# A recurrent block with a sorted mixture of experts: reordered SyncE arms, two places for sorted sums, one step of the sort on GpSimd

### Which function is being tuned?

```
xn = layernorm(x)
s = x1 + corrected @ W_le + b_le          # x1 = filtered xn
topk_idx, topk_w = route(xn)              # 8 of 64 experts
coef = zeros(T, 64).at[t, topk_idx].add(topk_w)
g = einsum('th,ehi->tei', xn, Wg); u = einsum('th,ehi->tei', xn, Wu)
moe_out = einsum('tei,eih->th', silu(g) * u * coef[:, :, None], Wd)
shared = silu(xn @ SWg) * (xn @ SWu) @ SWd
out = x + s * silu(moe_out + shared)
```

### Which lines change?

VectorE now runs the third unit of the first pass before it finishes the positions, and GpSimd computes the product of levels and jumps for it. The sorted sums get two places (`yr[0]`, `yr[1]`, alternating by segment) with a semaphore each. On SyncE: the arm of a segment's last pair stands first in the branch, the other arm holds one plain loop instead of unrolled ones; the later weights of a lead stand apart as `odd_weights`, and one more set of weights (`fourth`) is loaded ahead of the segments; the stores of segment coefficients and the last load of sorted rows come earlier (`stored_ahead`); one load of coefficients for the second pass moves from segment 1 to the end. At the end GpSimd finishes four blocks instead of three, and PE adds the scattered sums itself for two blocks instead of five; VectorE adds them for the others.

```diff
-        yr = flat[:, 2 * ST * XW:2 * ST * XW + SEG]
+        yr = [flat[:, at:at + SEG] for at in (2 * ST * XW, 2 * ST * XW + SEG + BLK)]
...
-        END_BANKS = (misc, u_bank(0), u_bank(1), u_bank(2), u_bank(3), g_bank)
+        END_BANKS = (g_bank, u_bank(0), u_bank(1), u_bank(2), u_bank(3), misc)
...
-        STATIC = (6, 4, 2, 2)
+        STATIC = (6, 4, 1, 1)
-        HERE = 3
-        STORES = (0, 3, 1, 4, 2, 5, 6, 7)
+        BY_POOL = 4
+        BY_PE = 6
+        STORES = (0, 1, 4, 2, 5, 6, 3, 7)
... (SyncE)
+            fourth = experts_at(more + (PA + 1))
+            sp.wait_ge(gu_l_ready, 4)
+            load_gate_up(fourth, 1)
...
             def coefs_looped(s, i, u, n):
-                sp.wait_ge(sgc_ready, n - (3 - u + not_pool(s, 2)))
+                sp.wait_ge(h_ready, n - (3 - u))
...
             def static_lead(s, i):
                 n = unit_of(s, i)
-                lead(sorted_pairs[2 * i + 1], sorted_pairs[2 * i], n, lambda u: coefs(s, i, u, n))
+                if i > 1 or s > 0 and i > 0:
+                    odd_weights(sorted_pairs[2 * i + 1], n)
+                lead(sorted_pairs[2 * i], n, lambda u: coefs(s, i, u, n))
             def static_trail(s, i, behind):
...
-                if s == 1 and i == 0:
-                    load_rows(3)
-                    coefs_of_use(n_uses_1 + 1)
+                if s == 0 and i == 1:
+                    stored_ahead()
+                if s > 0 and i == 0 and s + 2 < NS:
+                    store_coefs(s + 2)
...
             def rest(s, i):
-                with sp.If(doubles[s] > i + 1):
+                with sp.If(doubles[s] < i + 2):
+                    static_trail(s, i, 0)
+                with sp.Else():
                     if i + 1 < STATIC[s]:
                         static_trail(s, i, 2 * i + 2)
                         static_lead(s, i + 1)
                         rest(s, i + 1)
                     else:
-                        later_doubles(sp, first[s], doubles[s], lambda n, k: looped(s, n, k), i + 1)
+                        if i == 0 and s > 0 and s + 2 < NS:
+                            store_coefs(s + 2)
+                        with sp.Fori(i + 1, 14) as k:
+                            with sp.If(k < doubles[s]):
+                                looped(s, sp.snap(k * 4 + first[s], min_val=N1 + 8, max_val=N1 + 4 * 80), k)
                         n = first[s + 1] - 4
                         trail(...)
-                with sp.Else():
-                    static_trail(s, i, 0)
+            def stored_ahead():
+                store_coefs(2)
+                load_rows(3)
...
             for s in range(1, NS):
-                sp.wait_ge(coef_s_out, 32 * (s + 1))
+                if s > 1:
+                    odd_weights(sorted_pairs[1], first[s])
+                sp.wait_ge(coef_s_out[s], 32)
                 static_lead(s, 0)
-                if s + 1 < NS:
-                    store_coefs(s + 1)
                 rest(s, 0)
...
-            coefs_of_use(n_uses_1 + 2)
+            for a in range(n_uses_1 + 1, n_uses_1 + 3):
+                coefs_of_use(a)
... (VectorE, the sort)
-            then(dve.tensor_tensor(jump[:, :], starts[:, 1:n_g], starts[:, 0:LV], ALU.subtract))
-            then(dve.tensor_tensor(picked, reach[:, :, 0:LV], jump[:, :].unsqueeze(1).to_broadcast([P, NT, LV]),
-                                   ALU.mult))
+            dve.tensor_tensor(jump[:, :], starts[:, 1:n_g], starts[:, 0:LV], ALU.subtract).then_inc(jump_ready, 1)
+            first_pass(2)
+            dve.wait_ge(picked_ready, 1)
             then(dve.tensor_reduce(pos_f[:, :], picked, AX.X, ALU.add))
             dve.tensor_tensor(pos[:, :], pos_f[:, :], behind[:, :], ALU.add).then_inc(pos_ready, 1)
-            first_pass(2)
... (VectorE, the sorted sums and the end)
-                if s > 0:
-                    dve.wait_ge(yr_out[b], 64 * s)
-                dve.tensor_copy(yr[:, b * BLK:(b + 1) * BLK], misc).then_inc(yr_ready[b], 1)
+                if s > 1:
+                    dve.wait_ge(yr_out[s % 2][b], 64 * (s // 2))
+                dve.tensor_copy(yr[s % 2][:, b * BLK:(b + 1) * BLK], misc).then_inc(yr_ready[b], 1)
...
+            add_moe(3)
             add_sums(NS - 1, 0)
-            scale(3)
+            add_moe(4)
             add_sums(NS - 1, 1)
-            for k in range(HERE + 1, NB):
+            add_moe(5)
+            for k in range(BY_POOL, NB):
                 scale(k)
-                add_input(k - 1)
-            add_input(NB - 1)
+                add_input(k)
... (GpSimd)
             for n in range(2, 4):
                 first_pass(n)
+            pool.wait_ge(jump_ready, 1)
+            pool.tensor_tensor(picked, reach[:, :, 0:LV], jump[:, :].unsqueeze(1).to_broadcast([P, NT, LV]),
+                               ALU.mult).then_inc(picked_ready, 1)
             low_a(2, 2)
             pool.wait_ge(pos_ready, 1)
```

More of the change, by code:

```diff
@@ L322, in recurrent_block_kernel @@
         totals_ready = sem("totals_ready")
+        jump_ready = sem("jump_ready")
+        picked_ready = sem("picked_ready")
         pos_ready = sem("pos_ready")
@@ L329, in recurrent_block_kernel @@
         coef_s_ready = sem("coef_s_ready")
-        coef_s_out = sem("coef_s_out")
+        coef_s_out = [sem(f"coef_s_out{s}") for s in range(NS)]
         xs_h_ready = sem("xs_h_ready")
@@ L356, in recurrent_block_kernel @@
         yr_ready = [sem(f"yr_ready{b}") for b in range(2)]
-        yr_out = [sem(f"yr_out{b}") for b in range(2)]
+        yr_out = [[sem(f"yr_out{i}{b}") for b in range(2)] for i in range(2)]
         moe_in = [sem(f"moe_in{s}") for s in range(NS)]
@@ L598, in store_coefs @@
                                  coef_s[s % 2][a * NE:(a + 1) * NE, :].rearrange("r (i p) -> r i p", p=P)
-                                 ).then_inc(coef_s_out, 16)
+                                 ).then_inc(coef_s_out[s], 16)
             def experts_at(k):
@@ L604, in experts_at @@
                         for m in range(PAIR)]
-            third = experts_at((doubles[0] + 16) // 18 * 2 + PA)
+            more = (doubles[0] + 16) // 18 * 2
+            third = experts_at(more + PA)
             sp.wait_ge(gu_l_ready, 2)
             load_gate_up(third, 0)
+            fourth = experts_at(more + (PA + 1))
+            sp.wait_ge(gu_l_ready, 4)
+            load_gate_up(fourth, 1)
             for a in range(n_uses_1 - 2, n_uses_1):
@@ L619, in _ @@
             load_row_coefs(2)
-            sp.wait_ge(coef_s_out, 32)
+            sp.wait_ge(coef_s_out[0], 32)
             for u in range(4):
@@ L635, in coefs_looped, with odd_weights, lead @@
             def coefs_looped(s, i, u, n):
-                sp.wait_ge(sgc_ready, n - (3 - u + not_pool(s, 2)))
+                sp.wait_ge(h_ready, n - (3 - u))
                 load_s_coefs(s, i * 2 + u // 2, u)
-            def lead(odd, even, n, coefs_of):
+            def odd_weights(odd, n):
                 sp.wait_ge(gu_l_ready, n - N1)
                 load_gate_up(odd, 1)
+            def lead(even, n, coefs_of):
                 coefs_of(0)
@@ L674, in looped @@
                       lambda u: coefs_looped(s, i - 1, u, before))
-                lead(experts_at(i * 2 + (PA + 1)), experts_at(i * 2 + PA), n, lambda u: coefs_looped(s, i, u, n))
+                odd_weights(experts_at(i * 2 + (PA + 1)), n)
+                lead(experts_at(i * 2 + PA), n, lambda u: coefs_looped(s, i, u, n))
             def rest(s, i):
-                with sp.If(doubles[s] > i + 1):
+                with sp.If(doubles[s] < i + 2):
+                    static_trail(s, i, 0)
+                with sp.Else():
                     if i + 1 < STATIC[s]:
@@ L694, in _ @@
                 rest(0, 1)
+                odd_weights(sorted_pairs[1], first[1])
+            with sp.Else():
+                stored_ahead()
             for s in range(1, NS):
-                sp.wait_ge(coef_s_out, 32 * (s + 1))
+                if s > 1:
+                    odd_weights(sorted_pairs[1], first[s])
+                sp.wait_ge(coef_s_out[s], 32)
                 static_lead(s, 0)
-                if s + 1 < NS:
-                    store_coefs(s + 1)
                 rest(s, 0)
@@ L716, in store @@
             def store(k):
-                if k < HERE:
+                if k < BY_POOL:
                     sp.wait_ge(pool_res_ready, k + 1)
                 else:
-                    sp.wait_ge(res_ready, k - HERE + 1)
+                    sp.wait_ge(res_ready, k - BY_POOL + 1)
                 sp.dma_start(out_rows[:, block_columns(k)], gt[k]).then_inc(res_out, 16)
@@ L724, in _ @@
                 later_b_coefs(p)
-            for b in range(2):
-                sp.wait_ge(yr_out[b], 16 * NT // 2)
+            for i in range(2):
+                for b in range(2):
+                    sp.wait_ge(yr_out[i][b], 16 * NT // 4)
             for k in range(NB):
@@ L949, in to_bank @@
                 i = AT_END.index(what)
```

(26 more changed lines are left out.)

### Where does the old version spend its time?

One profiled execution on the slowest core, in us unless ns is written; L12 is line 12 of the kernel. 1 busy time (PEld: TensorE's weight loads), 2 busy tenths in 40 slices (PEclk: granted clock), 3 DMA queues, 4 the chain that ended last, 5 costly groups with the idle time before them and its releaser, 6 DMA issues.

```text
span 349.8 us, 5788 instructions
## 1 busy us (share of the span) xinstructions
PE 286.4 (82%) x1282; PEld 229.2 (66%) x1283; DVE 278.5 (80%) x687; ACT 190.2 (54%) x379; POOL 180.5 (52%) x182
## 2 busy tenths in 40 slices
PE   0485945997788999999899999794996967899984
PEld 0384944676556888888678888573774745678752
DVE  5999999995799897985579999571796476598765
ACT  1657353666434565666677777453664453456521
POOL 2155528510146777715446565444452788766580
PEclk9966555999988999999999999996999889899999
DMA  7400000033334776479565553585245471447405
GB/s 230 146 0 0 3 1 0 1 63 60 90 111 130 215 222 197 144 212 245 182 196 183 182 192 108 164 201 169 85 133 137 146 195 49 150 131 197 164 30 210
DMA packets 43514, 46.13 MB, mean 132 GB/s; under 512 B 12368, under 2 KB 30800, under 8 KB 43472
## 3 DMA queue, kind: packets, MB, share of 16 engines
q1 hardware_dynamic: 40912, 40.39, 40.7%
q0 software_dynamic: 2560, 5.31, 4.7%
HBM read 36.14 MB, written 9.54 MB: 131 GB/s over the span
## 4 chain that ended last, share of the span: by engine, by line
PE 45%; DVE 27%; issue 8%; POOL 6%; DMA 6%; SPq 3%; ACT 3%; ACTq 0%; DVEq 0%; POOLq 0%
PE gu_ps L741 9%; PE gu_ps L743 9%; PE gu_ps L742 9%; PE y_ps L741 4%; PE y_ps L742 4%; PE y_ps L743 4%; POOL moe_rows L1905 3%; POOL sgc_all L1871 3%; DMA raw_gu<-in_wgu 2%; DVE work L1537 2%; DVE bn L1423 2%; DMA moe_rows<-xc,ids 2%; DVE gtaken L1526 1%; ACT sg_all L1259 1%; DVE ext L1438 1%
## 5 line engine op out<-in xcount | busy, mean ns | idle before, releaser
L1259 ACT ACTIVATE sg_all<-gu_ps 128x512 f32<-128x512 f32 x92 | 55.0, 598 | 46.2 <-PE gu_ps L743 35.9
L1574 DVE TENSOR_TENSOR y_ps<-y_ps,sgc_all 128x512 f32<-128x512 f32 x84 | 58.5, 697 | 26.9 <-POOL sgc_all L1871 20.9
L1871 POOL TENSOR_TENSOR sgc_all<-sg_all,sfc 128x512 f32<-128x512 f32 x40 | 51.7, 1294 | 45.5 <-ACT sg_all L1259 24.7
L1265 ACT ACTIVATE hh_all<-y_ps 128x512 fp32r<-128x512 f32 x92 | 55.1, 599 | 34.5 <-DVE y_ps L1574 33.8
L1582 DVE TENSOR_TENSOR hl_all<-y_ps,hh_all 128x512 fp32r<-128x512 f32 x92 | 62.6, 681 | 3.4 <-ACT hh_all L1265 3.4
L1890 POOL DMA_INDIRECT rows_sorted<-xc,pos x32 | 32.6, 1019 | 9.6 <-issue 9.6
L1905 POOL DMA_INDIRECT moe_rows<-xc,ids x32 | 32.0, 999 | 9.8 <-issue 9.5
L1871 POOL TENSOR_TENSOR sgc_all<-sg_all,cb_a 128x512 f32<-128x512 f32 x14 | 18.1, 1292 | 20.1 <-ACT sg_all L1259 18.3
L741 PE MATMUL gu_ps<-xs_h,gu_l 128*128 128x512 f32 x44 | 19.0, 432 | 11.0 <-ACT sg_all L1259 7.5
L1864 POOL TENSOR_TENSOR wa_l<-raw_a,wa_h 128x384 fp32r<-128x384 f32 x5 | 5.8, 1159 | 36.0 <-ACT wa_h L1241 36.0
L741 PE MATMUL gu_ps<-hh_all,wd_l 128*128 128x512 f32 x44 | 19.5, 443 | 3.2 <-DVE hl_all L1582 3.2
(11 more groups left out here) (299 smaller groups left out, 809.0 us busy)
## 6 DMA issues: line engine op xcount, KB each, us to landing
sfc<-coef_by_rank_sorted SPq DMA_DIRECT2D x44, 256.0 KB, 3.8
cb_a<-coef_by_expert SPq DMA_DIRECT2D x40, 256.0 KB, 4.0
raw_gu<-in_wgu SPq DMA_DIRECT2D x48, 64.0 KB, 2.2
xc<-rows_sorted SPq DMA_DIRECT2D x4, 528.0 KB, 7.9
x_sb<-in_x SPq DMA_DIRECT2D x8, 256.0 KB, 5.0
xc<-moe_rows SPq DMA_DIRECT2D x8, 256.0 KB, 5.9
out_y<-work SPq DMA_DIRECT2D x8, 256.0 KB, 2.1
raw_wd<-in_wd SPq DMA_DIRECT2D x44, 32.0 KB, 2.9
```

Of the source, the lines that this page charges most:

```text
L1259: act.activation(sg[b], g_bank, ACT.Silu).then_inc(silu_ready, 1)
L1265: act.activation(hh[q], u_bank(q), ACT.Copy).then_inc(hh_ready, 1)
L1574: dve.tensor_tensor(u_bank(q), u_bank(q), by, ALU.mult).then_inc(h_ready, 1)
L1871: pool.tensor_tensor(sgc[b], sg[b], cb[:, b * BLK:(b + 1) * BLK], ALU.mult).then_inc(sgc_ready, 1)
```

### How long did it take before?

| what | value |
| --- | --- |
| median of 3 runs | 351.83 us (351.83 to 352.33) |
| profiled execution: time, span | 351.69 us, 349.8 us |
| busy: PE, DVE, ACT, POOL | 286.4, 278.5, 190.2, 180.5 us |
| chain that ended last: PE, DVE, issue, POOL, DMA | 45%, 27%, 8%, 6%, 6% |
| PE busy from 110 to 150 us, of 40 | 40.00 us, granted clock 1.00 |
| PE busy from 225 to 300 us, of 75 | 60.98 us, granted clock 0.86, 0.93, 0.88 by 25 us |
| first and last of PE's five sums of a block at the end | 334.34 us, 344.76 us |

### What was predicted before the run?

TensorE sets the pace when fed; losses are holes in its work with slow matmuls behind them. Gains of 1.5 + 5 + 1.5 + 2 + 2 = 12 us, taken as 11 for reopening holes, give 341 us, range 334 to 349.

### What happened to the run time?

Run time went down by 3.8%.

The changed kernel takes 338.21 us (median of 4 runs, 336.69 to 339.27) against 351.83 us before (4 runs, 350.54 to 352.33): a ratio of 0.962, 95% interval 0.957 to 0.967. The profiled execution took 339.27 us, its span is 337.4 us.

The account below looks back on a forecast made before the run.

Parts of the forecast that it names:

- A shorter long arm in SyncE's branch: SyncE's 3.20 us of issue behind its store, ahead of a taken last-pair arm, shrinks to perhaps half: 1.5 us.
- The loads moved out of segment 1: Segments: TensorE's 4.63 us stand for a weight load and some 2 us of slow matmuls; 5 of 6.6 us counted.
- The second place for the sorted sums: Segments: the 2.61 us scatter that held the sums' only place goes, counted as 2 us.
- The sort: First pass: third unit runs earlier, TensorE resumes about 2.2 us sooner; part may wait at first sorted rows: 1.5 us.
- The end: PE adds scattered sums for two blocks, not five, about 1 us a block; VectorE takes three additions: 2 us net.
- Holes that reopen: Holes tend to reopen elsewhere, so 11 us of the summed 12 us gain was taken.
- The way to a slower kernel: SyncE pays 3.2 us for the long-arm jump at six further doubles of segments 0 and 1: about 360 us; slower 0.14.
- The hint that short jumps are cheap: SyncE at the end of segment 0: short jumps past arms look cheap; no size given.

### Why was the forecast right, and where its terms were off?

The forecast was 341 us in a range of 334 to 349, with 12 us of gains and 1 us off for holes that open elsewhere; 338.21 us were measured. The main cause is the feeding of the sorted segments: segments 1 to 3 became 14.8 us shorter (65.67 to 50.83 us, counted between the first matmuls of segments on TensorE), with 10.7 us less idle time of TensorE in them. Three parts of the change made most of it, each shown by putting it back in the changed kernel: in the traces the three put-backs lengthen the segments concerned by 11.1 us in all. What the other moved loads and stores of SyncE add was not tried alone.

- *A shorter long arm in SyncE's branch: the term that was mis-sized, and its mechanism misread.* The forecast had one 3.2 us stretch of issue shrink by half, because the arm of the last pair now stands first and the jump comes behind its loads; it counted 1.5 us. There were four such gaps before, 3.5 to 4.4 us each, one at the end of each segment. With the order of the arms alone put back the kernel took 336.98 us and no gap returned, so the order is not it. With the long arm's loop unrolled again as well it took 342.25 us, about 5.4 us more than the changed kernel by the ratios to before, of which segments 1 to 3 show 2.8; gaps of 3.85 and 4.00 us stood ahead of the weights of segments 2 and 3. With the long arm and the last pair first the same gaps lay behind the last pair's loads, and the kernel took 340.33 us: the order then only moves the gap. So the cost comes with the long arm that the jump passes. In each of the eleven gaps of the three kernels with a long arm, one of the 31 instruction transfers of the queue q14 starts 1.45 to 2.31 us after the gap opens. The Trainium skill, "Runtime: NRT & Kernel Launch", section "Instruction fetch mechanics", says that a taken branch to a target outside the pages held in the instruction memory must fetch that page before going on. The traces agree by these eleven transfers, and by a gap of 5.82 us in the changed kernel that is a wait for ScalarE and holds none. One jump does not fit length alone: in the kernel of 342.25 us the one at the end of segment 0 showed neither gap nor transfer, and why stays open. That the forecast got this gain is luck in part: it came with the shorter arm and not with the order that it was forecast for.
- *The loads moved out of segment 1: right, 5 us forecast, about 3.9 measured.* With the load of sorted rows and the load of coefficients put back into segment 1 the kernel took 340.70 us and segment 1 was 4.59 us longer; ScalarE stood 3.97 us for gate and up weights behind them, TensorE 2.92 us, and it then ran at 0.43 us a matmul. The forecast kept something back for the row load among segment 0's loads: segment 0 took 56.92 us before and 56.23 with the loads put back, against 57.12 to 58.09 in the six kernels that have it there.
- *The second place for the sorted sums: right, 2 us forecast, about 3.4 measured.* With one place the kernel took 341.06 us, segment 3 was 2.46 us longer, and VectorE and ScalarE waited 11 us in all for scatters, as the segments now end before the scatters do.
- *The sort: 1.5 us forecast, not seen at segment 0.* The forecast allowed that the first sorted rows would take part of the 2.2 us. TensorE waited 1.87 us for them, and segment 0 began 76.09 us after the first shared matmul against 75.88 before. With the sort as before TensorE waited 1.14 us for them and the kernel took 340.14 us, in an interval that overlaps; the worth of the new sort, from nothing to 3 us, stays open.
- *The end: 2 us forecast, 1.65 measured, by another path.* TensorE did finish its last block sums 4.5 us sooner behind its last gate matmul (15.45 to 10.96 us). VectorE, with three additions more, then ran without a pause from 325.6 to 332.8 us. And the span ends with GpSimd. The first and last lines of the program's end after the change (line, engine, instruction: duration ns, start us):

```profile
L92 SPq COMPARE_BRANCH  x1: 38/38/38, 334.9 to 334.9; - x1
...
L92 POOLq DRAIN  x1: 6632/6632/6632, 330.6 to 330.6; - x1
...
L92 SPq EVENT_SEMAPHORE  x1: 17/17/17, 337.4 to 337.4; - x1
```

SyncE has seen the last store land at 334.9 us; GpSimd's drain, a closing instruction that starts with its last addition, ends 6.63 us on at 337.2 us, and only then does the program end. Before, that drain ended at 345.4 us, 4 us ahead of the stores. The fourth block on GpSimd thus seems to cost the end 2.3 us; a kernel with three was not run.

- *Holes that reopen: 1 us forecast, 2.84 in the profiled execution.* The 16 scatters of the last two segments, at about 1.27 us each, now hold the second pass: GpSimd runs them without a break until 302.3 us, and TensorE stands 3.11 us for the unit that GpSimd weighs behind them. How much follows depends on the clock after it, which was not the same in every kernel's profiled execution (40.71 us for the second pass with the order of the arms put back, after the same hole).
- *The way to a slower kernel*, a costly jump at each further double of segments 0 and 1, did not come: SyncE issued through segment 0 with under 1.4 us between loads. The hint that short jumps are cheap, read from the end of segment 0 before, held there: 0.68 us lay between the last load of that segment and the first of the next.

By the ratios, putting back the long arm (with the order), the loads and the one place adds to 12.7 us of the 13.4 us that the whole change gives (0.038 of 352); by plain differences of medians it adds to 9.4. Each has an uncertainty of some 3 us, and they were not shown to be independent. The sum of the forecast came within 3 us of the result partly because its errors cancel: the branch and the second place gave more than forecast, the moved loads and the end less, the sort perhaps nothing, and the reopened hole took more.

### What carries over to other kernels?

When a queue that issues loads stands idle for some microseconds with no semaphore to wait for, look at the branch between the two loads and at how much code it skips: a short arm took the cost away, while turning the arms round with the long one only moved it. Large transfers that nobody needs soon belong far from small ones that the next unit waits for. Before work is given to an engine at the end of a kernel, look at what that engine still does after its last instruction.

### What did the runs show of the hardware?

GpSimd's closing drain took 6.63 to 6.64 us in all eight kernels, from the start of its last addition of 1.27 us.

A jump of SyncE past a long unrolled arm showed a gap of 3.5 to 4.4 us in eleven of twelve places, each with an instruction transfer in it; past the short arm, with only the order of the arms put back, the ends of segments 2 and 3 showed under 1 us.

The granted clock of TensorE was not the same after the same idle time. The windows view gives the granted clock after the scatters' hole (window, length, busy times of PE, PEld, DVE, ACT and POOL, then clock, DMA share, GB/s), in the changed kernel:

```profile
304.00:312.00 8.00, 6.96 (x19) 5.49 (x20) 6.00 (x10) 3.36 (x7) 3.36 (x3) 0.58 0.87 246
```

and in the kernel with the order of the arms put back:

```profile
304.00:312.00 8.00, 7.89 (x36) 6.48 (x37) 6.26 (x11) 4.85 (x9) 5.16 (x4) 1.00 0.98 292
```

TensorE had stood 3.11 us in the first and 3.13 us in the second; the first ran on at the lower level, 1.2 GHz, for about 5.5 us, the second at 2.4 GHz. Their second passes, 43.30 and 40.71 us, hold the same idle time (6.0 us) and differ by 13 matmuls at the lower clock, so a difference of 2 us between two traces of near-equal kernels need not come from the change.
